# First attention of an eight-layer kernel: score maxima dealt one at a time by a time table, and the first three half groups with the logarithm added on TensorE

## The chip, the cores and the metric

One core of one Trainium2 chip runs the whole program. The metric is device microseconds of one launch; the median over runs is compared. The program is one launch of eight layers in sequence, and only the first of them, an attention, is touched here.

## The reference, cut to what matters

The input is 2 x 1024 tokens of 128 features. Four blocks follow, each of an attention and a feed-forward layer with layer norms ahead of them. The changed layer is the first attention:

```python
qkv = hidden_states @ w_attn + b_attn            # 16 heads of 8
scores = einsum('bhqd,bhkd->bhqk', q, k) * 8 ** -0.5
mask[q, k] = -log(q_minus_k_distance + 1) below the diagonal, -inf above it
attn = softmax(scores + mask, axis=-1)
out = einsum('bhqk,bhkd->bhqd', attn, v) @ w_proj + b_proj
```

(The two middle lines are shortened.) The rest of the program keeps its code.

## The kernel before, in words

The attention works in 8 **units**: a batch of 1024 tokens and 4 of its 16 heads. A unit goes through its scores twice.

The first pass finds the row maxima. Its scores have queries on partitions; they are cut into 24 pieces ("far" and "near", 512 to 128 keys wide, for two pairs of heads), and each piece has two single jobs, one for each head of the pair (`e` 0 and 1): a matmul with 48 rows of contraction (`scores_by_query`, L581), which puts the scores into one of three PSUM banks (`MAX_BANKS = 3`), and a step of VectorE that reads the bank (`maximum`: L795 for far, L799 for near). The head `e` uses rows from 64·e on of the PE array. A job's matmul waits until the job three before it has left its bank. So there are 48 jobs in a unit. When all 48 are in, VectorE splits the maxima into three bf16 parts (`split_maxima`, L809 to L815), TensorE turns them (`turn_maxima`, L588), ScalarE copies them (L727), and small DMAs put them beside the queries.

The second pass has keys on partitions. It is cut into 12 **groups** of 512 to 128 queries, and each group into two **halves** of two heads: 24 halves in a unit, 192 in all. For a half TensorE computes two scores with the maxima in them (L604), ScalarE takes the exponential (L714), and the weight 1 / (distance + 1) is put on in one of two ways. In a half that GpSimd takes (the set `BY_POOL`) it multiplies the exponentials by a table (L515), and on the diagonal TensorE adds a small mask (L616). In any other half TensorE adds the logarithm of that table to the scores, with four matmuls of 128 rows (L611, L612), and GpSimd does nothing. 128 of the 192 halves go to GpSimd. Three groups later, at the end of an odd half, the group is multiplied with the values (`times_v`, L633).

All engines follow one list (`schedule`). It is keyed by half: in a half stand, in this order, its scores and exponentials, then the jobs of the first pass that were dealt to it (they belong to the next unit), then `times_v` of three groups before. Unit 0's first pass stands ahead of everything, and so do the first 4 pieces of unit 1 (`FIRST_OF`). The other pieces are dealt to halves by `pieces_at`. The window for the pieces of unit u (`window`) ends ten halves before unit u begins; at that half, number 14 of its unit, the split is placed behind the jobs of that half, and `turn_maxima` one half later. `shares` fills `BY_POOL` by a running account of GpSimd's time.

Before the change a piece is dealt whole, both jobs into one half, and the dealing takes `2 * width + 300` for the time of a half and `2 * piece_width + 150` for that of a piece.

Of the kernel before, what the change touches and what calls it, by code (L numbers as in the profile page):

```python
# [13 lines left out]
ALU = mybir.AluOpType  # L14
ACT = mybir.ActivationFunctionType
AX = mybir.AxisListType

P = 128
# [5 lines left out]
TPC = CH // P  # L24
# [200 lines left out]
def l0_attn(nc, m, A, sem, sb, norm):  # L225
# [6 lines left out]
    UNITS = B * G  # L232
# [5 lines left out]
    STACKED = HD * len(SLOTS_Q)  # L238
    HALF = 64
    LONG = STACKED + 3  # L240
    SCALE = HD ** -0.5
    BUFS, RING, LAG = 3, 6, 3
    MAX_BANKS = 3
# [8 lines left out]
    before = sb("l0a_before", [P, CH + P], BF16)  # L252
    parts = sb("l0a_parts", [P, 3, 2, 2 * CH], BF16)
    vones = sb("l0a_vones", [P, NT, H, HD + 1])
    qs = sb("l0a_qs", [P, BUFS, 2, S], BF16)
# [49 lines left out]
    NG = len(GROUPS)  # L305
# [11 lines left out]
    def width(n):  # L317
        qc, kt = GROUPS[n]
        return min(CH, P * (kt + 1) - CH * qc)

    def piece_width(n):
        kind, i, _ = PIECES[n]
        return S - i * P - CH if kind == "far" else min(CH, S - i * P)

    HALVES = 2 * NG

    def window(u):
        return (0, HALVES - 10) if u == 1 else ((u - 1) * HALVES - 10, (u - 1) * HALVES + HALVES - 10)

    FIRST_OF = {1: 4}

    def pieces_at():
        at = {}
        for u in range(1, UNITS):
            first, end = window(u)
            span = [2 * width(h // 2 % NG) + 300 for h in range(first, end)]
            cost = [2 * piece_width(n) + 150 for n in range(NP)]
            cost = cost[FIRST_OF[u]:] if u in FIRST_OF else cost  # L340
            n = spent = gone = 0
            for h, t in zip(range(first, end), span):
                gone += t
                while n < len(cost) and (spent + cost[n] / 2) * sum(span) <= gone * sum(cost):
                    at.setdefault(h, []).append((u, n + NP - len(cost)))
                    spent += cost[n]
                    n += 1
            assert n == len(cost)
        return at

    PIECES_AT = pieces_at()

    def diagonal(n):
        qc, kt = GROUPS[n]
        return kt // TPC == qc
# [6 lines left out]
    def shares():  # L362

        by_pool, pool, gone = set(), 0.0, 0.0
        for h in range(UNITS * HALVES):
            n = h // 2 % NG
            k = 2 * width(n)
            gone += 1.75 * k
            if h == ROOTS_AT:  # L370
                pool += 2600
            if pool + (1500 if diagonal(n) else 0) <= gone and h < LAST_BY_POOL:
                by_pool.add(h)
                pool += 80 + 2.25 * k
        return by_pool

    BY_POOL = shares()
    POOL_COUNT = list(itertools.accumulate(h in BY_POOL for h in range(UNITS * HALVES)))

    def schedule():  # L380

        yield from (("max", 0, n) for n in range(NP))
        yield from ((what, 0, 0) for what in ("split", "turn_max", "take_max"))
        yield from (("max", 1, n) for n in range(FIRST_OF[1]))
        due = {}
        for u in range(UNITS):
            for n in range(NG):
                for p in range(2):
                    at = 2 * (u * NG + n) + p
                    due.setdefault(at, []).append(("exp", u, (n, p)))  # L390
        for at, pieces in PIECES_AT.items():
            due[at] += [("max", u, n) for u, n in pieces]
        for u in range(UNITS):
            for n in range(NG):
                at = 2 * (u * NG + n)
                due.setdefault(at + 2 * LAG + 1, []).append(("times_v", u, n))
                if n in LAST:
                    for what, late in (("take_num", 2), ("turn_num", 3)):
                        due.setdefault(at + 2 * LAG + late, []).append((what, u, LAST.index(n)))
                    due.setdefault(at + 2 * LAG + 4, []).insert(0, ("divide", u, LAST.index(n)))  # L400
            if u:
                for what, late in (("split", 0), ("turn_max", 1)):
                    due.setdefault(window(u)[1] + late, []).append((what, u, 0))
                due.setdefault(window(u)[1] + 2, []).insert(0, ("take_max", u, 0))
        for c in range(EARLY):
            at = window(UNITS - 1)[1] + 6 + c
            due[at].append(("turn_o", UNITS - 1, c))
            due[at + 1].append(("take_o", UNITS - 1, c))
            due[at + 3].append(("project", UNITS - 1, c))
            due[at + 4].append(("add", UNITS - 1, c))  # L410
            due[at + 12].append(("normalise", UNITS - 1, c))
        for n in range(PREPARED):
            due[PREPARE_AT + 2 * n].append(("prepare", 0, n))
        for at in sorted(due):
            yield from due[at]
# [128 lines left out]
    def tensor(pe, following):  # L544
# [21 lines left out]
                pe.wait_ge(*FREED[job])  # L566
            return BANK[job]

        def scores_by_query(u, n):

            kind, i, pair = PIECES[n]
            k = u * NP + n
            if n == 0:
                pe.wait_ge(stack_in[u % BUFS], STACK * (u // BUFS + 1))
            wd = piece_width(n)
            first = S - wd if kind == "far" else i * P
            for e in range(2):
                rows = slice(HALF * e, HALF * e + STACKED)
                if 2 * k + e >= MAX_BANKS:
                    pe.wait_ge(max_set, 2 * k + e - MAX_BANKS + 1)  # L580
                nc.tensor.matmul(m.ps[:, (2 * k + e) % MAX_BANKS, 0:wd], qs[rows, u % BUFS, pair, i * P:(i + 1) * P],  # L581
                                      ks[rows, u % BUFS, pair, first:first + wd], start=True, stop=True).then_inc(a_mm, 1)

        def turn_maxima(u, _):
            pe.wait_ge(nparts_set, u + 1)
# [165 lines left out]
    def vector(dve, following):  # L751
# [32 lines left out]
        dve.wait_ge(m.ln_xnT, norm.value(NC - 1))  # L784
        nc.vector.memset(m.ps[:, 7, :], 0.0).then_inc(cleared, 1)

        def maximum(u, n):
            kind, i, pair = PIECES[n]
            k = u * NP + n
            wd = piece_width(n)  # L790
            for e in range(2):
                h, scores = 2 * pair + e, m.ps[:, (2 * k + e) % MAX_BANKS, 0:wd]
                dve.wait_ge(a_mm, 2 * k + e + 1)
                if kind == "far":
                    nc.vector.tensor_reduce(negrest[:, h, i:i + 1], scores, AX.X, ALU.max, negate=True).then_inc(max_set, 1)  # L795
                    continue
                if i < TPC:
                    dve.wait_ge(max_set, 2 * (u * NP + NTH["far", i, pair]) + e + 1)
                nc.vector.tensor_tensor_reduce(out=scores, in0=scores, in1=before[:, 0:wd], scale=-1.0,  # L799
                                               scalar=negrest[:, h, i:i + 1] if i < TPC else 3e38, op0=ALU.add, op1=ALU.min,  # L800
                                               accum_out=negmax[:, u % 2, h, i:i + 1]).then_inc(max_set, 1)

        def split_maxima(u, _):
            dve.wait_ge(max_set, 2 * NP * (u + 1))
# [2008 lines left out]
```

## Time and profile before

| | |
|---|---|
| median of 3 runs | 1056.29 us (1056.2 to 1058.47) |
| profiled execution | 1055.35 us, of it span 1053.5 us |
| PE, weight loads, VectorE, ScalarE, GpSimd busy | 894.2, 606.9, 633.0, 464.4, 520.5 us |
| mean granted clock of TensorE | 0.901 |
| scores of the first half (L604) | from 64.43 us |
| scores of the last unit | from about 334.1 us on |

The profile's span begins with the first instruction and ends with the last one. A busy share is that of an engine over the whole span, so it says little of one stage: the attention's second pass, with the first pass of the next unit in it, fills 64 to 366 us. In a timeline, `x2` on a matmul row is two matmuls, and the duration is that of both together; a matmul's modelled end lies some 0.2 us after its last column went in, so the start of the next row shows better when PE was free.

### The profile page before, as it was taken

How to read it: one execution, taken by the hardware profiler on the slowest of the kernel's cores; microseconds unless marked ns; L12 is line 12 of the kernel's file. 1: busy time of each engine (PE TensorE's matmuls, PEld its weight loads, DVE VectorE, ACT ScalarE, POOL GpSimd, SP SyncE).
4: the chain of work that ended last, by engine and by line, in shares of the span. 5: the costliest groups of instructions: out<-in, count | busy, mean ns of one | idle time of the engine just before them, and what ended most of it. 6: DMA issues, size and time to landing. Idle time of an engine off the chain costs nothing. (4 is left out here: it accounts for less than half of the span.)

```text
span 1053.5 us, 18106 instructions
## 1 busy us (share of the span) xinstructions
PE 894.2 (85%) x6388; PEld 606.9 (58%) x6388; DVE 633.0 (60%) x1768; ACT 464.4 (44%) x1119; POOL 520.5 (49%) x504
## 2 busy tenths in 40 slices
PE   5689999999999987577997999995999995499992
PEld 3123334333334466454665889994885765399982
DVE  6987777777773456766786657874005555543334
ACT  5145565566566644253114747764533231042220
POOL 3646986897897823732223435555100011266661
PEclk9559989999999999676999889997999997699996
DMA  6800111011000000010000000302000000266664
GB/s 202 242 2 7 26 32 25 8 32 32 2 1 2 1 17 8 16 41 1 1 2 1 21 11 21 139 1 81 1 1 1 1 21 21 97 219 219 211 221 131
DMA packets 38751, 55.78 MB, mean 53 GB/s; under 512 B 7066, under 2 KB 26146, under 8 KB 38534
## 3 DMA queue, kind: packets, MB, share of 16 engines
q1 hardware_dynamic: 36154, 49.50, 15.6%
q0 software_dynamic: 2496, 5.12, 1.6%
q8 instruction: 52, 0.85, 0.3%
q14 instruction: 37, 0.30, 0.1%
q10 hardware_dynamic: 12, 0.01, 0.0%
HBM read 43.47 MB, written 10.94 MB: 52 GB/s over the span
## 5 line engine op out<-in xcount | busy, mean ns | idle before, releaser
L515 POOL TENSOR_TENSOR arena<-arena 128x1024 f32<-128x1024 f32 (+3 forms) x100 | 195.6, 1990 | 38.1 <-ACT arena L714 38.1
L799 DVE CUSTOM_DVE_ANT_0 ps<-ps,arena 128x512 f32<-128x512 f32 (+3 forms) x256 | 148.6, 639 | 48.7 <-PE ps L581 48.1
L714 ACT ACTIVATE arena<-ps 128x512 f32<-128x512 f32 (+3 forms) x320 | 137.6, 489 | 87.7 <-PE ps L612 59.8
L581 PE MATMUL ps<-arena 48*128 48x512 bf16 (+3 forms) x384 | 104.5, 371 | 25.4 <-DVE arena L799 13.7
L156 POOL TENSOR_SCALAR vareps<-meanvar 128x4 f32<-128x4 f32 x32 | 8.2, 257 | 172.1 <-DVE meanvar L103 171.0
L581 PEld LDWEIGHTS ps<-arena 48*128 48x128 bf16 x384 | 28.5, 95 | 93.3 <-DVE arena L799 52.2
L2280 PE MATMUL ps<-arena 128*128 128x128 f32 x624 | 77.5, 278 | 0.0
L604 PE MATMUL ps<-arena 51*128 51x512 bf16 (+3 forms) x384 | 74.7, 348 | 0.6 <-ACT arena L727 0.2
L2280 PEld LDWEIGHTS ps<-arena 128*128 128x128 f32 x624 | 74.1, 195 | 0.0
L633 PE MATMUL ps<-arena 128*9 128x512 f32 (+3 forms) x640 | 66.7, 493 | 0.6 <-POOL arena L515 0.4
L795 DVE TENSOR_REDUCE arena<-ps 128x1 f32<-128x512 f32 (+3 forms) x128 | 55.8, 484 | 18.0 <-PE ps L581 17.5
L515 POOL TENSOR_TENSOR xnT<-xnT,arena 128x1024 f32<-128x1024 f32 (+1 forms) x28 | 52.6, 1897 | 27.4 <-ACT xnT L714 27.4
L1595 PEld LDWEIGHTS ps<-arena 128*128 128x128 f32 x512 | 63.3, 194 | 2.8
L1595 PE MATMUL ps<-arena 128*128 128x128 f32 x512 | 63.3, 278 | 0.0
L2446 DVE TENSOR_TENSOR arena<-ps,arena 128x512 f32<-128x512 f32 x39 | 27.0, 692 | 57.8 <-PE ps L2280 57.0
L604 PEld LDWEIGHTS ps<-arena 51*128 51x128 bf16 x384 | 20.4, 94 | 67.1 <-ACT arena L714 31.2
L2240 POOL DMA_INDIRECT expert_rows<-arena x39 | 38.6, 990 | 40.0 <-ACT arena L2328 39.3
L2227 POOL DMA_INDIRECT arena<-token_rows,arena x39 | 38.1, 976 | 40.1 <-DVEq L2428 28.2
L2314 ACT ACTIVATE arena<-ps 128x512 f32<-128x512 f32 x39 | 23.3, 597 | 71.0 <-PE ps L2280 71.0
L202 PE MATMUL ps<-ident,xn 128*128 128x128 f32 x128 | 24.8, 332 | 33.2 <-ACT xn L123 21.1
L123 ACT ACTIVATE xn<-x,shift,rstd 128x128 f32<-128x128 f32 x92 | 37.5, 482 | 33.6 <-POOL shift L165 33.6
L1646 ACT ACTIVATE arena<-arena 128x128 f32<-128x128 f32 x128 | 37.9, 297 | 31.0 <-DVE arena L1769 31.0
(349 smaller groups left out, 2061.5 us busy)
## 6 DMA issues: line engine op xcount, KB each, us to landing
arena<-in_L_ffn_w SPq DMA_DIRECT2D x39, 512.0 KB, 3.7
arena<-scratch SPq DMA_DIRECT2D x32, 192.0 KB, 3.9
arena<-in_L_ffn_w SPq DMA_DIRECT2D x16, 256.0 KB, 3.4
scratch<-arena SPq DMA_DIRECT2D x12, 256.0 KB, 2.9
arena<-expert_rows SPq DMA_DIRECT2D x8, 256.0 KB, 4.5
scratch<-arena SPq DMA_DIRECT2D x4, 384.0 KB, 3.2
scratch<-arena SPq DMA_DIRECT2D x12, 128.0 KB, 2.9
x<-in_x SPq DMA_DIRECT2D x4, 256.0 KB, 4.3
```

Source lines behind the costliest of these rows:

```text
L515: nc.gpsimd.tensor_tensor(e, e, weight[:, at:at + k].unsqueeze(1).broadcast_to([P, 2, k]), ALU.mult).then_inc(weighed, 1)
L581: nc.tensor.matmul(m.ps[:, (2 * k + e) % MAX_BANKS, 0:wd], qs[rows, u % BUFS, pair, i * P:(i + 1) * P], ks[rows, u % BUFS, pair, first:fir ...
L604: mm = nc.tensor.matmul(m.ps[:, bank, 0:wd], ks[rows, u % BUFS, p, kt * P:(kt + 1) * P], qs[rows, u % BUFS, p, CH * qc:CH * qc + wd], star ...
L633: mm = nc.tensor.matmul(m.ps[PAD * h:PAD * h + HD + 1, 7, 0:wd], vones[:, b * TB + kt, u % G * GH + h, :], probs(u * NG + n)[:, h, 0:wd], ...
L714: nc.scalar.activation(probs(g)[:, 2 * p + e, 0:wd], m.ps[:, BANK[h, e], 0:wd], ACT.Exp, scale=SCALE).then_inc(exps, 1)
L795: nc.vector.tensor_reduce(negrest[:, h, i:i + 1], scores, AX.X, ALU.max, negate=True).then_inc(max_set, 1)
L799: nc.vector.tensor_tensor_reduce(out=scores, in0=scores, in1=before[:, 0:wd], scale=-1.0, scalar=negrest[:, h, i:i + 1] if i < TPC else 3e ...
L1595: mm = nc.tensor.matmul(m.ps[:, 4 + n % 2, j * P:(j + 1) * P], hT[:, n % 2, f, j * P:(j + 1) * P], w2c[:, e % 2, f, :], start=False, stop= ...
L1646: ins = nc.scalar.activation(square[:, j, :], z[:, n % 3, j, :], ACT.Square, accum_out=ss[:, n % 4, j:j + 1])
L2227: nc.gpsimd.indirect_dma_start(xg[:, s % RING, :], None, m.token_rows, bass.IndirectOffsetOnAxis(ap=token_i[:, s:s + 1], axis=0),).then_in ...
L2240: nc.gpsimd.indirect_dma_start(m.expert_rows, bass.IndirectOffsetOnAxis(ap=target_i[:, s:s + 1], axis=0), y[:, s % RING, :], None,).then_i ...
L2280: mm = nc.tensor.matmul(m.ps[:, 2 * (s % 2) + half, f * P:(f + 1) * P], w_up[:, s % WBUFS, at + f * P:at + (f + 1) * P], xgT[:, s % 2, :], ...
```

## The change

Three things change, all in the first attention.

1. The jobs of the first pass are dealt singly: `PIECES_AT` now holds (piece, e), and `scores_by_query` and `maximum` handle one job. The order of the jobs stays.
2. The dealing goes by a table of times in nanoseconds, `time_of_half` for what a half takes and `time_of_piece` for what a job takes on VectorE. `pieces_at` moves behind `shares`, as it asks which halves GpSimd takes.
3. `FIRST_BY_LOG = 3`: GpSimd takes no half below number 3, and the window of unit 1's jobs begins at half 3, so the first three halves hold no job.

```diff
+    FIRST_BY_LOG = 3
     def window(u):
-        return (0, HALVES - 10) if u == 1 else ((u - 1) * HALVES - 10, (u - 1) * HALVES + HALVES - 10)
+        return (FIRST_BY_LOG, HALVES - 10) if u == 1 else ((u - 1) * HALVES - 10, (u - 1) * HALVES + HALVES - 10)
...
-            span = [2 * width(h // 2 % NG) + 300 for h in range(first, end)]
-            cost = [2 * piece_width(n) + 150 for n in range(NP)]
...
-            if pool + (1500 if diagonal(n) else 0) <= gone and h < LAST_BY_POOL:
+            if pool + (1500 if diagonal(n) else 0) <= gone and FIRST_BY_LOG <= h < LAST_BY_POOL:
...
+    def time_of_half(h):
+        n = h // 2 % NG
+        k = width(n)
+        t = 2 * (20 + 0.42 * k)
+        if h not in BY_POOL:
+            t += 100 + 4 * 0.46 * k
+        elif diagonal(n):
+            t += 200
+        if h % 2:
+            t += 200 + 1.65 * width((h // 2 - LAG) % NG)
+        if any((h - 2 * LAG - 4) % HALVES == 2 * m for m in LAST):
+            t -= 500
+        return t
+    def time_of_piece(n):
+        return 50 + 1.15 * piece_width(n) if PIECES[n][0] == "far" else 140 + 1.05 * piece_width(n)
+    def pieces_at():
+        at = {}
+        for u in range(1, UNITS):
+            first, end = window(u)
+            jobs = [(n, e) for n in range(FIRST_OF.get(u, 0), NP) for e in range(2)]
+            span = [time_of_half(h) for h in range(first, end)]
+            cost = [time_of_piece(n) for n, _ in jobs]
+            k = spent = gone = 0
+            for h, t in zip(range(first, end), span):
+                gone += t
+                while k < len(jobs) and (spent + cost[k] / 2) * sum(span) <= gone * sum(cost):
+                    at.setdefault(h, []).append((u, jobs[k]))
+                    spent += cost[k]
+                    k += 1
...
-        def scores_by_query(u, n):
+        def scores_by_query(u, at):
+            n, e = at
...
-            for e in range(2):
-                rows = slice(HALF * e, HALF * e + STACKED)
-                if 2 * k + e >= MAX_BANKS:
-                    pe.wait_ge(max_set, 2 * k + e - MAX_BANKS + 1)
...
+            rows = slice(HALF * e, HALF * e + STACKED)
+            if 2 * k + e >= MAX_BANKS:
+                pe.wait_ge(max_set, 2 * k + e - MAX_BANKS + 1)
```

`maximum` loses its loop over `e` in the same way.

## Rows read from the trace of the kernel before

**Rows 1.** Unit stretches: us; PE, PEld, DVE, ACT, POOL busy (x); PEclk, DMA, GB/s

```profile
64.40:106.00 41.60, 38.51 (x235) 13.47 (x234) 32.05 (x100) 22.08 (x51) 30.11 (x16) 0.84 0.03 9
106.00:142.40 36.40, 33.93 (x262) 13.12 (x258) 27.67 (x88) 22.27 (x51) 31.72 (x18) 1.00 0.10 21
142.40:182.70 40.30, 38.26 (x262) 14.51 (x258) 28.70 (x91) 22.20 (x51) 31.84 (x17) 0.87 0.10 22
182.70:220.60 37.90, 35.10 (x262) 13.53 (x260) 29.06 (x91) 23.25 (x54) 31.57 (x17) 0.95 0.11 25
...
295.70:334.10 38.40, 35.55 (x266) 15.07 (x262) 20.21 (x70) 23.10 (x53) 32.25 (x17) 0.96 0.01 2
```

**Rows 2.** Line L581, 106 to 142.4 us: PE's idle time until what (us, times)

```profile
  DVE arena L799: 5.6, 13
  DVE arena L795: 2.3, 7
```

**Rows 3.** Timeline at the start of unit 5: start us, us, engine, line, operation [idle before]

```profile
258.07 0.38 PE L581 MATMUL ps<-arena 48*128 48x512 bf16 x2
258.29 0.44 PE L604 MATMUL ps<-arena 51*128 51x512 bf16 x2
258.49 0.76 DVE L799 CUSTOM_DVE_ANT_0 ps<-ps,arena 128x512 f32<-128x512 f32 x1 [0.20 <-PE ps L581]
259.17 0.14 DVE L799 DVE_READ_ACCUMULATOR2_ANT arena<- 128x1 f32 x1
...
259.37 0.28 PE L581 MATMUL ps<-arena 48*128 48x256 bf16 x1 [0.58 <-DVE arena L799]
```

**Rows 4.** Timeline of one half with the logarithm, in unit 0 and in unit 5

```profile
70.82 0.81 PE L604 MATMUL ps<-arena 51*128 51x512 bf16 x2
...
73.57 0.61 PE L581 MATMUL ps<-arena 48*128 48x512 bf16 x2
...
271.77 0.39 PE L604 MATMUL ps<-arena 51*128 51x512 bf16 x2
...
273.24 0.39 PE L581 MATMUL ps<-arena 48*128 48x512 bf16 x2
```

**Rows 5.** Timeline from 64 us on: the first halves, and the split of unit 1

```profile
64.43 0.60 PE L604 MATMUL ps<-arena 51*128 51x512 bf16 x2
...
65.80 1.94 DVE L795 TENSOR_REDUCE arena<-ps 128x1 f32<-128x384 f32 x4
...
66.23 4.66 POOL L515 TENSOR_TENSOR xnT<-xnT,arena 128x1024 f32<-128x1024 f32 x2 [17.23 <-ACT xnT L714]
...
92.40 0.54 DVE L809 CAST arena<-arena 128x32 bf16<-128x32 f32 x1
...
93.50 0.30 DVE L815 TENSOR_TENSOR arena<-arena 128x32 bf16<-128x32 f32 x1
```

**Rows 6.** Stretch of unit 1: length, VectorE busy on L795 alone, then on L799 alone

```profile
106.00:142.40 36.40, 7.00 (x16) 1.00 0.10 21
...
106.00:142.40 36.40, 19.12 (x64) 1.00 0.10 21
```

**Rows 7.** Timeline around the split in unit 5

```profile
281.39 1.22 DVE L809 CAST arena<-arena 128x32 bf16<-128x32 f32 x1
281.80 0.23 PE L604 MATMUL ps<-arena 51*128 51x128 bf16 x2
...
282.55 0.23 PE L604 MATMUL ps<-arena 51*128 51x128 bf16 x2
...
283.17 0.30 DVE L815 TENSOR_TENSOR arena<-arena 128x32 bf16<-128x32 f32 x1
...
283.31 0.39 PE L581 MATMUL ps<-arena 48*128 48x512 bf16 x2
...
283.73 1.29 DVE L795 TENSOR_REDUCE arena<-ps 128x1 f32<-128x512 f32 x2 [0.25 <-PE ps L581]
...
284.49 0.61 PE L588 MATMUL ps<-arena 128*12 128x128 bf16 x8
```

More of the change, by code:

```diff
@@ L326, in l0_attn @@
     HALVES = 2 * NG
+    FIRST_BY_LOG = 3
     def window(u):
-        return (0, HALVES - 10) if u == 1 else ((u - 1) * HALVES - 10, (u - 1) * HALVES + HALVES - 10)
+        return (FIRST_BY_LOG, HALVES - 10) if u == 1 else ((u - 1) * HALVES - 10, (u - 1) * HALVES + HALVES - 10)
     FIRST_OF = {1: 4}
[L334 to L337, printed above, removed]
-            span = [2 * width(h // 2 % NG) + 300 for h in range(first, end)]
-            cost = [2 * piece_width(n) + 150 for n in range(NP)]
[L340 to L351, printed above, removed]
     def diagonal(n):
@@ L377, in l0_attn @@
     BY_POOL = shares()
+    def time_of_half(h):
[27 more added lines that the diff above has]
+                    k += 1
+            assert k == len(jobs)
+        return at
+    PIECES_AT = pieces_at()
     POOL_COUNT = list(itertools.accumulate(h in BY_POOL for h in range(UNITS * HALVES)))
     def schedule():
-        yield from (("max", 0, n) for n in range(NP))
+        yield from (("max", 0, (n, e)) for n in range(NP) for e in range(2))
         yield from ((what, 0, 0) for what in ("split", "turn_max", "take_max"))
-        yield from (("max", 1, n) for n in range(FIRST_OF[1]))
+        yield from (("max", 1, (n, e)) for n in range(FIRST_OF[1]) for e in range(2))
         due = {}
@@ L567, in free_bank @@
             return BANK[job]
-        def scores_by_query(u, n):
+        def scores_by_query(u, at):
+            n, e = at
             kind, i, pair = PIECES[n]
             k = u * NP + n
-            if n == 0:
+            if n == 0 and e == 0:
                 pe.wait_ge(stack_in[u % BUFS], STACK * (u // BUFS + 1))
@@ L576, in scores_by_query @@
             first = S - wd if kind == "far" else i * P
-            for e in range(2):
-                rows = slice(HALF * e, HALF * e + STACKED)
-                if 2 * k + e >= MAX_BANKS:
-                    pe.wait_ge(max_set, 2 * k + e - MAX_BANKS + 1)
-                nc.tensor.matmul(m.ps[:, (2 * k + e) % MAX_BANKS, 0:wd], qs[rows, u % BUFS, pair, i * P:(i + 1) * P],
-                                      ks[rows, u % BUFS, pair, first:first + wd], start=True, stop=True).then_inc(a_mm, 1)
+            rows = slice(HALF * e, HALF * e + STACKED)
+            if 2 * k + e >= MAX_BANKS:
+                pe.wait_ge(max_set, 2 * k + e - MAX_BANKS + 1)
+            nc.tensor.matmul(m.ps[:, (2 * k + e) % MAX_BANKS, 0:wd], qs[rows, u % BUFS, pair, i * P:(i + 1) * P],
+                             ks[rows, u % BUFS, pair, first:first + wd], start=True, stop=True).then_inc(a_mm, 1)
         def turn_maxima(u, _):
@@ L785, in vector, with maximum @@
         nc.vector.memset(m.ps[:, 7, :], 0.0).then_inc(cleared, 1)
-        def maximum(u, n):
+        def maximum(u, at):
+            n, e = at
             kind, i, pair = PIECES[n]
@@ L790, in maximum @@
             wd = piece_width(n)
[L791 to L801, printed above, removed]
+            h, scores = 2 * pair + e, m.ps[:, (2 * k + e) % MAX_BANKS, 0:wd]
+            dve.wait_ge(a_mm, 2 * k + e + 1)
+            if kind == "far":
+                nc.vector.tensor_reduce(negrest[:, h, i:i + 1], scores, AX.X, ALU.max, negate=True).then_inc(max_set, 1)
+                return
+            if i < TPC:
+                dve.wait_ge(max_set, 2 * (u * NP + NTH["far", i, pair]) + e + 1)
+            nc.vector.tensor_tensor_reduce(out=scores, in0=scores, in1=before[:, 0:wd], scale=-1.0,
+                                           scalar=negrest[:, h, i:i + 1] if i < TPC else 3e38, op0=ALU.add, op1=ALU.min,
+                                           accum_out=negmax[:, u % 2, h, i:i + 1]).then_inc(max_set, 1)
         def split_maxima(u, _):
```

## The prediction

> **What bounds the kernel now.** I first cut the trace into one stretch for each unit of the attention, from the scores of its first half to those of the next unit's first half [rows 1]. The reader is to see that no engine is full: in unit 1 (106.0 to 142.4 us) PE is busy 33.93 of 36.40 us, GpSimd 31.72, VectorE 27.67, ScalarE 22.27. PE works its list in order, so what matters is what it waits for inside that order. Second view: the waits of the first pass's matmuls (L581) in the same stretch [rows 2]. PE stood idle 5.6 + 2.3 = 7.9 us there until VectorE had left a bank. Third view: the timeline at a unit's start [rows 3]. Two jobs of one piece go in at 258.07 and the next scores at 258.29, so both took 0.22 us of PE together. VectorE reads the first from 258.49, 0.42 us after it went in, and is ready for the next at 259.17, 0.68 us later; the matmul that needs the freed bank starts at 259.37, 0.20 us after that, with 0.58 us of idle PE ahead of it. So a job that is the fourth in a row costs PE most of a VectorE step, and what stands behind it in PE's list, `times_v` and the next scores, waits too. The attention lies on the path in full: every later layer starts from its output, so I carry a gain or loss in it through to the end one to one. I work against the profiled execution, 1055.35 us with a span of 1053.5 us.
>
> **Part 1: the first three halves.** Their logarithm moves to PE, their maxima go to later halves, and GpSimd gives up three multiplications there and takes three more at halves 4, 8 and 9. A half with the logarithm takes PE 73.57 - 70.82 = 2.75 us at the lower granted clock and 273.24 - 271.77 = 1.47 us at the full one [rows 4]. In unit 0 the granted clock is still at the lower level at first (its mean there is 0.84 [rows 1]); denser work on PE may bring the full level sooner, so three halves take between 2.75 + 2 x 1.47 = 5.7 us and 3 x 2.75 = 8.3 us. VectorE pays for that: today it runs straight on into unit 1's maxima at 65.80 and begins the split at 92.40 [rows 5]; afterwards it has nothing to do until half 3 brings jobs, at 64.43 + 5.7 or + 8.3, and 0.22 + 0.42 = 0.64 us for scores and arrival [rows 3]. The 40 jobs left for halves 3 to 13 are then its work: 48 jobs of a unit take 7.00 + 19.12 = 26.1 us [rows 6], the 8 jobs of the first four pieces, all 512 wide, 4 x 0.65 + 4 x 0.68 = 5.3 of that [rows 3, 7], which leaves 20.8 us. The end falls between 70.8 + 20.8 = 91.6 us and 73.4 + 20.8 = 94.2 us where VectorE never starves. I take the middle, 92.9, and 1.0 us of starving behind `times_v`: 93.9 against 92.40, **+1.5 us**, with -1 and +3.5 as the ends. GpSimd's multiplications are hidden: nine halves in a row, at most 4.66 / 2 = 2.33 us each, from about 71 us on end near 92 us, and group 5, the last of them, is first asked for in half 17. If unit 0 became 4 us shorter that cover would be gone. The tables for the logarithm are there in time, since GpSimd's queue had run dry 17.23 us before 66.23 us [rows 5].
>
> **Part 2: the split behind the next unit's first job.** I worked the two dealings out from the code. In the old one half 14 of a unit gets no job, so on VectorE the split follows the unit's last maximum at once: in unit 5 it runs from 281.39 to 283.47, and PE turns the parts at 284.49 with nothing late [rows 7]. In the new one half 14 of units 0 to 5 gets one job of the next unit, 512 wide, and within a half jobs stand ahead of the split. VectorE then waits for PE to reach half 14: its scores and logarithm last until 282.55, the job is read 0.42 us later (as 283.31 and 283.73 show for the jobs of half 15) and takes 1.29 / 2 = 0.65, so the split begins at 283.6 and, with the 1.4 us that it took from 92.40 to 93.80 [rows 5] or the 2.08 here, ends at 285.0 to 285.7. PE is at `turn_maxima` by 284.7 at the latest, and behind its wait in PE's queue stand the scores of half 16 and all that follows. That is 0.3 to 1.0 us of new waiting, I take 0.65, six times: **+4 us**, between 0 (if a slow stretch of PE hides it) and +6.
>
> **Part 3: jobs that stand alone.** Two jobs with different `e` run side by side on PE [rows 3]. Dealt singly, 74 halves of units 1 to 6 hold an odd number of jobs (14, 16, 10, 12, 16 and 6), so one of them goes in alone and fills the slot that two shared. For the widest that slot is 0.22 us, so each odd half costs half a slot, 0.11 us: 74 x 0.11 = 8.1 us. In eight of them the lone job is of `e` = 1 and only scores follow, so its partner in the next half can still share a slot: 8 x 0.22 = 1.8 us back. Narrower jobs take less, so I put the rest, 6.3, at **+5.5 us**, between 0 (where PE waits anyhow) and 8. The Trainium skill, in "TensorE: Matmul & The Clock Gate", Part 3 on packing small matmuls, has the rule that matmuls in different row groups run at once in the array; it speaks against this part of the change. The trace agrees, with two jobs in 0.22 us; by the rule alone the price of the lone jobs would be the full 8.1 us.
>
> **Part 4: crowding against relief.** The time table gives more jobs to halves that are long for PE. Halves 2 to 4, where now 4, 2 and 2 jobs stand, mostly get one, and three banks are enough for that. But inside a half the jobs come after the logarithm and ahead of `times_v`. Four or more jobs in one half meet now three times in each of units 1 to 6 (always exactly four); afterwards unit 1 has halves of 4, 6, 6 and 4, units 2 and 5 have 4, 4, 5, 5 and 4, and unit 4 has 4, 6 and 6. Jobs past the third in their half were 3 a unit; they become 8, 7, 5, 7, 7 and 5, or 21 more in six units. At 0.4 to 0.68 us for each they would cost 8 to 14 us. The relief: of 7.9 us idle in a unit [rows 2] I expect a fourth to a third to go, as the pairs at halves 2, 3, 4 and 7 stop waiting, 2.0 to 2.6 us a unit or 12 to 16 us. I see no reason to favour either and take **0**; the ends are +10 and -12.
>
> **The sum.** 1.5 + 4 + 5.5 + 0 = +11 us on the profiled execution: 1055.35 + 11 = 1066.4. The median of the runs lies 0.9 us above that execution, so the prediction is 1067 us.
>
> **The rivals.**
> *Relief wins (faster).* The place is halves 0 to 7 and 9 to 13 of units 1 to 6. If the even dealing takes away half of PE's idle time for VectorE instead of a third, and crowded halves drain while PE has other work, a unit gains 3.95 us: 6 x 3.95 = 23.7, and with the 11 us of parts 1 to 3 the sum is -13, about 1044 us. For it: 7.9 us idle a unit is there to be had, and GpSimd's 31.7 us [rows 1] leaves room for it. Against it: jobs behind a logarithm cannot start before it ends. It decides from a net relief of 11 / 6 = 1.8 us a unit on.
> *The clock.* Unit 1 ran at the full granted clock in 36.40 us; unit 2 at a mean of 0.87 in 40.30; unit 3 at 0.95 in 37.90, and units 4 to 6 are like it (the last, at 0.96, took 38.40) [rows 1]. If units 2 to 6 lost it, they would gain 3.9 us once and some 1.5 us four times, about 9.7, and the time would be 1057. If instead each of six units had one more such stretch, +1.5 x 6 = +9, or 1076. Which way it goes no row of before decides.
> *It does not do what it says.* PE's list has slack at these places, so parts 2 and 3 hide in waits that are there anyway, and part 1 breaks even: 1056 us.
>
> **How the numbers follow.** The sum with its own spread (1060 to 1073): 0.54. Relief wins, near 1044: 0.17. The clock better, near 1057: 0.09, and worse, near 1076: 0.10. Nothing, 1056: 0.10. About 0.2%, or 2.1 us, is what a measurement can tell from no change. Slower takes the sum, the worse clock and some half of the better one: 0.69. The same takes the last rival and the rest of the better clock: 0.14. Faster is 0.17. The range runs from 1053, which leaves relief out, to 1078, which takes in the worse clock and the upper ends of parts 1 and 4 in part.
>
> **What would show it.** In the trace after: half 3's scores between 70 and 73 us; the split of unit 1 (L809) near 94 us and behind a read of 512 in each of units 0 to 5, with PE waiting for L815 ahead of L588; lone L581 rows of about 0.22 us between scores; PE idle for VectorE about as long as now, but in fewer and longer waits. The prediction is wrong if PE's idle time for VectorE falls below 6 us a unit, or if units 2 to 6 all run at the granted clock of unit 1.

## The result and the profile after

The changed kernel takes 1079.61 us (median of 10 runs, 1073.68 to 1083.2) beside 1060.01 us for the kernel before (10 runs, 1056.2 to 1064.19): a ratio of 1.0182, interval [1.0154, 1.0209]. It is slower, as forecast, and lies 1.6 us above the upper end of the range. The profiled execution of after took 1073.67 us, span 1071.9 us, 18.4 us more than the profiled one of before (span 1053.5 us). Line numbers of the attention are 21 higher in the new file: L602 are the jobs' scores, L625 the scores of a half, L632 and L633 the logarithm, L654 `times_v`, L820 and L816 the maxima, L830 to L836 the split, L609 `turn_maxima`.

The page after, busy times and granted clock in 40 slices (tenths):

```profile
PE 906.6 (85%) x6392; PEld 612.5 (57%) x6392; DVE 633.9 (59%) x1768; ACT 463.5 (43%) x1119; POOL 520.4 (49%) x504
PEclk9565999999999999778899789997999996599996
```

No engine has more instructions to do; PE is busy 906.6 us instead of 894.2 as more of its work ran at the lower granted clock. The stretches of the units after, in the columns of [rows 1]:

```profile
64.75:117.45 52.70, 49.64 (x242) 16.46 (x242) 33.23 (x103) 22.22 (x51) 30.97 (x17) 0.67 0.02 7
117.45:157.17 39.72, 35.06 (x263) 13.23 (x260) 28.48 (x89) 22.18 (x51) 31.24 (x16) 1.00 0.09 20
157.17:195.36 38.19, 34.80 (x263) 13.23 (x260) 28.09 (x90) 21.97 (x51) 31.78 (x16) 1.00 0.10 22
195.36:233.68 38.32, 34.65 (x262) 13.05 (x258) 28.03 (x91) 22.92 (x54) 31.99 (x17) 1.00 0.11 25
233.68:274.50 40.82, 35.97 (x260) 13.58 (x257) 28.33 (x88) 22.24 (x51) 31.47 (x17) 0.96 0.08 18
274.50:312.70 38.20, 34.81 (x262) 13.23 (x259) 28.09 (x90) 21.96 (x51) 31.76 (x16) 1.00 0.09 17
312.70:350.01 37.31, 34.41 (x262) 14.52 (x259) 20.33 (x67) 22.82 (x53) 31.80 (x16) 1.00 0.01 2
```

Of the 18.4 us, unit 0 holds 52.70 - 41.60 = 11.1. Units 1 to 6 take 232.6 us together (350.01 - 117.45) against 228.1 before, +4.5; 0.3 lies ahead of unit 0 and the last 2.5 behind unit 6. What follows unit 6 is work that the change does not touch; it took 719.4 us in this trace of before and 723.7 in a second one (below), beside 721.9 here, so these 2.5 us can't be put down to the change. The +4.5 flatters the change: before, units 2 to 6 ran at means of 0.87 to 0.96, after nearly all at 1.00. Unit 1, at 1.00 in both, went from 36.40 to 39.72.

Inside unit 0, the same columns:

```profile
64.75:70.90 6.15, 6.15 (x21) 3.19 (x22) 1.51 (x6) 2.74 (x6) 0.00 (x0) 0.66 0.00 1
70.90:76.40 5.50, 4.14 (x22) 1.08 (x21) 4.93 (x14) 5.08 (x11) 3.74 (x2) 0.94 0.01 1
76.40:93.50 17.10, 16.85 (x71) 4.08 (x71) 11.26 (x35) 5.34 (x12) 16.00 (x8) 0.52 0.00 1
...
97.00:110.50 13.50, 13.50 (x67) 4.64 (x66) 5.78 (x16) 4.66 (x11) 4.86 (x3) 0.52 0.01 2
```

The first three halves take 6.15 us, and the granted clock rises in them. It then falls again: from 76.40 on TensorE runs near its lower level (1.2 of 2.4 GHz) for 17 us, with PE busy 16.85 us of them and VectorE 11.26. There PE sets the pace, not VectorE. The same holds from 97.00 to 110.50. PE's idle time in unit 0 is what it was before (52.70 - 49.64 = 3.1 us and 41.60 - 38.51 = 3.1): the 11.1 us stand in its busy time. The timeline of unit 0 shows what it costs:

```profile
70.88 0.39 PE L625 MATMUL ps<-arena 51*128 51x512 bf16 x2
71.47 1.95 DVE L816 TENSOR_REDUCE arena<-ps 128x1 f32<-128x384 f32 x4 [5.21 <-PE ps L602]
...
78.02 1.89 PE L654 MATMUL ps<-xnT,arena 128*9 128x512 f32 x8
...
100.73 0.69 DVE L816 TENSOR_REDUCE arena<-ps 128x1 f32<-128x512 f32 x1 [3.26 <-PE ps L602]
101.34 0.23 DVE L830 CAST arena<-arena 128x32 bf16<-128x32 f32 x1
...
140.82 1.05 PE L654 MATMUL ps<-arena 128*9 128x512 f32 x8
```

VectorE waits 5.21 us for the first job. Eight matmuls of `times_v` take 1.89 us in the low stretch and 1.05 at the full clock (the last row, from unit 1). The split of unit 1 starts at 101.34 instead of 92.40 [rows 5]. VectorE was through with unit 1's jobs at 97.5; the read at 100.73 is the job of unit 2 that now stands ahead of the split, and VectorE waited 3.26 us for it.

A crowded half in unit 1 (number 5: the logarithm, and now six jobs instead of four), PE and VectorE:

```profile
121.94 0.88 PE L625 MATMUL ps<-arena 51*128 51x512 bf16 x2
...
123.87 0.44 PE L602 MATMUL ps<-arena 48*128 48x512 bf16 x3
124.30 0.76 DVE L820 CUSTOM_DVE_ANT_0 ps<-ps,arena 128x512 f32<-128x512 f32 x1 [1.57 <-PE ps L602]
...
125.17 0.73 PE L602 MATMUL ps<-arena 48*128 48x128 bf16 x3 [0.86 <-DVE arena L820]
125.83 0.41 PE L654 MATMUL ps<-arena 128*9 128x128 f32 x8
...
126.17 0.39 PE L625 MATMUL ps<-arena 51*128 51x512 bf16 x2
```

From 121.94 to 126.17 the half takes 4.23 us, against 114.69 - 111.92 = 2.77 before. VectorE is idle 1.57 us behind the logarithm; then three jobs fill the three banks, the fourth waits for VectorE, and PE stands for 0.86 us. Each engine waits for the other in turn.

The split with a job ahead of it, in unit 1 (to be set beside [rows 7]), and the wait behind it:

```profile
142.18 0.39 PE L602 MATMUL ps<-arena 48*128 48x512 bf16 x1
...
142.60 0.69 DVE L816 TENSOR_REDUCE arena<-ps 128x1 f32<-128x512 f32 x1 [1.25 <-PE ps L602]
...
143.21 0.42 DVE L830 CAST arena<-arena 128x32 bf16<-128x32 f32 x1
...
143.47 1.05 PE L654 MATMUL ps<-arena 128*9 128x512 f32 x8
...
144.20 0.30 DVE L836 TENSOR_TENSOR arena<-arena 128x32 bf16<-128x32 f32 x1
...
144.55 0.43 PEld L609 LDWEIGHTS ps<-arena 128*12 128x12 bf16 x8 [0.96 <-DVE arena L836]
144.55 0.61 PE L609 MATMUL ps<-arena 128*12 128x128 bf16 x8
```

PEld stands for TensorE's weight loads, PE for its matmuls. The wait of 0.96 us is one of the weight loads; the matmuls of `times_v` ran from 143.47 to 144.52, and those of `turn_maxima` follow at 144.55, so PE lost nothing here. The view of waits over units 1 to 6 (us, times, the longest):

```profile
PEld ps L609 <- DVE arena L836: 6.4, 6, 1.8
PE ps L609 <- DVE arena L836: 1.3, 2, 0.8
```

The two rows overlap in time and are not to be added. The weight loads wait in all six units, the matmuls in two only: 0.8 us in unit 4 and 0.5 in unit 6, where no job stands in half 14. In unit 0 the matmuls didn't wait for it either. Before, the weight loads waited 0.3 us once and the matmuls never.

The idle time of TensorE ahead of the jobs in unit 1, by what ended it (us, times), where [rows 2] has 5.6 and 2.3:

```profile
  DVE arena L820: 7.7, 15
  DVE arena L816: 1.3, 2
```

This view adds the weight loads' idle time to that of the matmuls. It gives 9.0 us instead of 7.9 in unit 1; over units 1 to 6 it is 47.3 us in 104 waits, where before has 47.7 in 120. The matmuls' own share over the same units, before (L581) and after (L602):

```profile
PE ps L581 <- DVE arena L799: 8.8, 25, 0.6
PE ps L581 <- DVE arena L795: 2.2, 8, 0.3
...
PE ps L602 <- DVE arena L820: 11.2, 29, 0.9
...
PE ps L602 <- DVE arena L816: 3.3, 10, 0.4
```

It rose from 11.0 to 14.5 us instead of falling. The matmuls also waited 2.5 us for ScalarE's copy ahead of turning finished numerators (L663), 0.3 before (L642), a wait that no part of the sum counted.

### The profile page after: what moved, and what is told of

Read it like the earlier page. It is cut to its first block and busy times, and to the rows that moved or that the text cites. A ratio compares the mean times of both kernels' runs of the same rounds, so it can differ in the third digit from the quotient of the medians.

```text
span 1071.9 us, 18114 instructions
## 1 busy us (share of the span) xinstructions
PE 906.6 (85%) x6392; PEld 612.5 (57%) x6392; DVE 633.9 (59%) x1768; ACT 463.5 (43%) x1119; POOL 520.4 (49%) x504
## 5 line engine op out<-in xcount | busy, mean ns | idle before, releaser
L537 POOL TENSOR_TENSOR arena<-arena 128x1024 f32<-128x1024 f32 (+3 forms) x102 | 200.2, 1996 | 62.0 <-ACT arena L735 61.7
L820 DVE CUSTOM_DVE_ANT_0 ps<-ps,arena 128x512 f32<-128x512 f32 (+3 forms) x256 | 150.2, 638 | 49.0 <-PE ps L602 48.1
L602 PE MATMUL ps<-arena 48*128 48x512 bf16 (+3 forms) x384 | 108.5, 369 | 27.5 <-DVE arena L820 15.3
L625 PE MATMUL ps<-arena 51*128 51x512 bf16 (+3 forms) x384 | 82.3, 344 | 3.2 <-ACT arena L748 1.5
L602 PEld LDWEIGHTS ps<-arena 48*128 48x128 bf16 x384 | 28.4, 95 | 88.6 <-DVE arena L820 47.8
L816 DVE TENSOR_REDUCE arena<-ps 128x1 f32<-128x512 f32 (+3 forms) x128 | 56.3, 484 | 33.0 <-PE ps L602 32.7
L654 PE MATMUL ps<-arena 128*9 128x512 f32 (+3 forms) x640 | 70.7, 519 | 0.6 <-POOL arena L537 0.4
L625 PEld LDWEIGHTS ps<-arena 51*128 51x128 bf16 x384 | 21.5, 94 | 76.2 <-ACT arena L735 31.6
L537 POOL TENSOR_TENSOR xnT<-xnT,arena 128x1024 f32<-128x1024 f32 (+1 forms) x26 | 48.0, 1867 | 19.2 <-ACT xnT L735 19.2
```

The source lines that it names most:

```text
L537: nc.gpsimd.tensor_tensor(e, e, weight[:, at:at + k].unsqueeze(1).broadcast_to([P, 2, k]), ALU.mult).then_inc(weighed, 1)
L625: mm = nc.tensor.matmul(m.ps[:, bank, 0:wd], ks[rows, u % BUFS, p, kt * P:(kt + 1) * P], qs[rows, u % BUFS, p, CH * qc:CH * qc + wd], star ...
L654: mm = nc.tensor.matmul(m.ps[PAD * h:PAD * h + HD + 1, 7, 0:wd], vones[:, b * TB + kt, u % G * GH + h, :], probs(u * NG + n)[:, h, 0:wd], ...
```

## The experiments

A ratio is against runs of the kernel before on the same chip. The length of a unit is read from its profiled execution, with the mean granted clock behind it. "After" is the changed kernel.

**Which part of the change.** *Without the logarithm at the start*, the rest as in after:

```diff
-    FIRST_BY_LOG = 3
+    FIRST_BY_LOG = 0
```

> The changed kernel without its third part: GpSimd takes halves 0 to 2 again and unit 1's jobs are dealt from half 0 on; single dealing by the time table stays in all units. After the change unit 0 (first scores of unit 0 to those of unit 1) took 52.7 us against 41.6 before, and units 1 to 6 together 232.5 against 228.1. Theory C (clock): unit 0 is long because 40 jobs in 11 halves leave PE waiting, so the granted clock stays at its lower level; with 14 halves the clock is as before, unit 0 takes 41 to 45 us, units 1 to 6 about 232, and the kernel is 0.3 to 0.8% slower than before. Theory L (logarithm): the three halves themselves and the idle VectorE put unit 0 back by 5 us and more; the same figures here, so this run tells C and L only from S. Theory S (single dealing): singly dealt jobs are what costs, in unit 0 too; unit 0 stays above 48 us and the kernel is 1.2% slower or more.

1076.74 us, 1.0162 [1.0086, 1.0238]; unit 0 49.98 us (0.68). Single jobs by the table carry most of the cost by themselves, and slow unit 0 too.

*The logarithm at the start alone*, in the kernel before:

```diff
-        return (0, HALVES - 10) if u == 1 else ...
+        return (3, HALVES - 10) if u == 1 else ...
-            if pool + (1500 if diagonal(n) else 0) <= gone and h < LAST_BY_POOL:
+            if pool + (1500 if diagonal(n) else 0) <= gone and 3 <= h < LAST_BY_POOL:
```

> The kernel before with only the third part of the change: halves 0 to 2 take the logarithm on PE and hold no jobs; pieces are dealt in pairs by the old table, into halves 3 to 13 for unit 1. C: the same 40 jobs in 11 halves, so PE waits as much and the clock is low in unit 0; unit 0 takes 48 to 53 us, units 1 to 6 as before, the kernel is 0.7 to 1.2% slower than before. L: unit 0 takes 46 to 50 us. S: unit 0 within 2 us of before (41.6), the kernel within 0.3% of before.

1063.79 us, 1.0047 [1.0011, 1.0083]. Its stretch of unit 0:

```profile
63.97:113.38 49.41, 44.09 (x241) 15.89 (x240) 32.00 (x100) 22.20 (x51) 30.53 (x17) 0.76 0.03 8
```

Unit 0 is 7.8 us longer than before, more than the +3.5 that Part 1 allowed. The two parts do not add up in unit 0 (8.4 and 7.8 alone, 11.1 together): in all three its mean clock is lower (0.68, 0.76 and 0.67, against 0.84).

*Jobs of unit 1 from half 0 again*, the logarithm kept:

```diff
-        return (FIRST_BY_LOG, HALVES - 10) if u == 1 else ...
+        return (0, HALVES - 10) if u == 1 else ...
```

> The changed kernel, but unit 1's jobs are dealt from half 0 on (12 of them into halves 0 to 2) while these three halves keep the logarithm on PE. C: VectorE is fed from the start and PE has dense work there, the clock comes up early and is kept for longer than in the changed kernel; unit 0 takes 42 to 46 us. L: the three halves still cost PE their logarithm; unit 0 takes 48 us or more. S: unit 0 takes 48 us or more as well.

1081.86 us, 1.0225 [1.0164, 1.0286]; unit 0 52.33 (0.66). Giving VectorE its three halves back gains nothing: its idle start is not what makes unit 0 long.

**Within the single dealing.** *Single jobs by the old times:*

```diff
-            span = [time_of_half(h) for h in range(first, end)]
-            cost = [time_of_piece(n) for n, _ in jobs]
+            span = [2 * width(h // 2 % NG) + 300 for h in range(first, end)]
+            cost = [piece_width(n) + 75 for n, _ in jobs]
```

> The changed kernel with jobs dealt singly but by the old times (2 x width + 300 for a half, width + 75 for a job), so the halves hold 1 to 4 jobs, 78 halves of units 1 to 6 an odd number, and half 14 one. Lone jobs: as many stand alone, so units 1, 2 and 5 stay at 39.3, 38.0 and 38.0 or more. Crowding: hardly a half holds more than 3, so unit 1 falls to 37.5 and units 2 and 5 to 37.0 or less. Split: no change from it.

1069.95 us, 1.014 [1.0074, 1.0207]. Units 1 and 5 at the full clock went from 39.72 to 37.60 and from 38.20 to 37.12; unit 6, at 1.00 in both too, didn't gain (37.31 and 37.41). The table costs 1 to 2 us in the first two.

*Both jobs of a piece in one half, the table kept:*

```diff
-            jobs = [(n, e) for n in range(FIRST_OF.get(u, 0), NP) for e in range(2)]
+            jobs = list(range(FIRST_OF.get(u, 0), NP))
...
-                    at.setdefault(h, []).append((u, jobs[k]))
+                    at.setdefault(h, []).extend((u, (jobs[k], e)) for e in range(2))
```

> The changed kernel with the time table kept, but both jobs of a piece dealt into the same half (no half holds an odd number of jobs; halves of 4 and 6 stay, and half 14 of most units holds none). The run without the third part was still 1.6% slower than before, so the single dealing by the table is the larger cost; three theories of what in it. At the full granted clock unit 1 takes 36.4 us before and 39.7 after, units 2 and 5 take 36.4 (seen in the run with the logarithm alone) and 38.2. Lone jobs: unit 1 falls to 38.3 or less, units 2 and 5 to 37.0 or less, the kernel gains 6 us or more on the changed one. Crowding: 4 to 6 jobs behind a logarithm and ahead of times_v are what costs; unit 1 stays above 38.7, units 2 and 5 above 37.3, the gain is under 5 us. Split: half 14 is empty again in most units, so 0.3 to 0.9 us a unit go.

1077.23 us, 1.0196 [1.0134, 1.0258]. Unit 5, at the full clock in both, beside 38.20 in after:

```profile
278.25:316.68 38.43, 34.48 (x262) 13.38 (x260) 29.38 (x90) 21.87 (x51) 31.66 (x16) 1.00 0.08 16
```

Without a single lone job the unit is no shorter: PE is busy 0.33 us less than in after and idle 0.56 us longer. Pairs crowd a little otherwise (halves of 4, 4, 4, 6 and 4 jobs, in after 4, 4, 5, 5 and 4, seven jobs past the third in both), so this doesn't price a lone job by itself; it shows that taking the lone jobs away doesn't take the cost away.

*The split ahead of the jobs of its half:*

```diff
-                for what, late in (("split", 0), ("turn_max", 1)):
-                    due.setdefault(window(u)[1] + late, []).append((what, u, 0))
+                due.setdefault(window(u)[1], []).insert(0, ("split", u, 0))
+                due.setdefault(window(u)[1] + 1, []).append(("turn_max", u, 0))
```

> The changed kernel with the split of the maxima placed ahead of the jobs of half 14 on VectorE (one line of the schedule moved). In the changed kernel PE waits 0.8 to 2.6 us a unit for L836 (the split's last step) ahead of turning the maxima, which it did not before. Split: these waits go and units 1 to 5 lose 0.5 to 1.0 us each, the kernel 3 to 6 us. Lone jobs and crowding: the wait goes but another takes its place, units 1 to 5 lose under 0.3 us each.

1080.08 us, 1.0199 [1.013, 1.0269]. The wait for the split in units 1 to 6, where only the weight loads still have one:

```profile
PEld ps L609 <- DVE arena L836: 2.1, 3, 1.1
```

The stretches of units 1, 4 and 6:

```profile
117.39:156.91 39.52, 34.90 (x263) 13.30 (x260) 28.58 (x89) 22.18 (x51) 31.22 (x16) 1.00 0.10 21
...
235.63:275.61 39.98, 35.95 (x261) 13.41 (x258) 28.00 (x87) 22.14 (x51) 31.43 (x17) 0.95 0.06 14
...
318.12:354.90 36.78, 34.22 (x262) 14.60 (x260) 19.59 (x64) 22.82 (x53) 31.77 (x16) 1.00 0.01 2
```

Of the weight loads' 6.4 us of waiting 2.1 are left. Where only they had waited, unit 1 gains 0.2 us (39.72 to 39.52) and unit 2 nothing (38.19 to 38.17). Where the matmuls had waited 0.8 and 0.5 us, unit 4 gains 0.8 (40.82 to 39.98, at 0.96 and 0.95) and unit 6 0.5 (37.31 to 36.78). In these four units the matmuls' own waits give the price.

*At most three jobs in a half for units 2 to 7*, the surplus one half earlier:

```diff
+            for h in range(end - 1, first, -1) if u > 1 else ():
+                mine = at.get(h, [])
+                at[h] = mine[-3:]
+                at[h - 1] = at.get(h - 1, []) + mine[:-3]
```

> The changed kernel with no more than three jobs in a half for units 2 to 7: what exceeds three goes to the half before. Unit 0 and its clock are untouched (52 to 53 us), unit 1 gets new jobs only in its second half and is nearly untouched. Dealing in pairs by the time table had left unit 5 at 38.4 us at the full clock (38.2 in the changed kernel, 36.4 in the old order), so lone jobs are out. Crowding: with three banks for three jobs the units at the full clock fall to 37.3 us or less (2, 3 and 5), and 4 falls below 39. If it is not crowding but the table's uneven dealing between groups, they stay at 37.8 or more.

1066.23 us, 1.0079 [1.005, 1.0107]. Units 0, 1 and 5:

```profile
64.40:113.93 49.53, 45.54 (x241) 16.07 (x241) 33.06 (x103) 22.19 (x51) 30.83 (x17) 0.76 0.03 7
113.93:150.81 36.88, 34.24 (x262) 13.24 (x259) 28.00 (x89) 22.10 (x51) 31.24 (x16) 1.00 0.11 22
...
264.00:301.18 37.18, 34.66 (x262) 13.27 (x258) 28.63 (x90) 21.93 (x51) 31.75 (x16) 1.00 0.09 17
```

In the units that ran at 1.00 in both, a cap of three (as many as there are banks) takes 2.84, 0.36, 1.02 and 0.55 us away (units 1, 3, 5 and 6), 1.2 on average or, carried over to all six, some 7 us. That isn't the pattern that was expected: unit 1, whose halves hold the jobs of units 2 and 3, gained most, and unit 3 stayed at 37.96, on the side of the rival. Still, crowding is the largest cost of the dealing by the table that a run shows. And by the code 102 halves of units 1 to 6 hold an odd number of jobs here, 74 in after: more lone jobs, and shorter units. Unit 0's instructions are those of after and still take 49.53 us here, at a mean clock of 0.76 instead of 0.67.

*Single jobs by the old times, with the split first* (the two edits above together):

> Single dealing by the old times, as in an earlier run of this study, now with the split placed ahead of half 14's jobs. That earlier run took, at the full granted clock, 37.6 us in unit 1, 38.1 in unit 4 and 37.1 in unit 5, where the old order of pairs takes 36.4, 35.8 and 36.4. Lone jobs: these stay at 37.4, 37.8 and 36.9 or more. Split: they fall to 36.7, 36.6 and 36.5 or less.

1069.05 us, 1.0098 [1.0055, 1.014]. Unit 4, at the full clock, went from 38.06 in the run with the old times alone to

```profile
232.75:269.81 37.06, 34.21 (x260) 13.04 (x258) 27.66 (x88) 22.25 (x51) 31.96 (x18) 1.00 0.09 22
```

so here the wait for the split cost 1.0 us; the matmuls' own wait for it had been 0.8. Against 35.76 for the old dealing at the full clock (below) 1.3 us stay, which lone jobs and their order share.

*One piece in each half for units 2 to 7*, the old dealing for unit 1, the split first, no logarithm at the start (the core of the edit):

```diff
+            if u == 1:
+                ...
+            else:
+                span, cost = [1] * len(span), [1] * NP
+                jobs = jobs[::2]
```

> What the three theories would build: the dealing of before for unit 1 (no logarithm first), for units 2 to 7 one whole piece in every half (48 jobs in 24 halves, two each, none alone, none crowded), and the split ahead of half 14's jobs. Not more than three banks are ever asked for in a half. Lone jobs and crowding together: units 2 to 5 at the full clock take 36.4 us or less as before, unit 6 some 2 us less than before at the same clock, and the kernel is 0 to 4 us faster than the kernel before. If instead the old dealing was fitted to the halves' length, units 2 to 5 take 37 us or more and the kernel is slower than before.

1077.06 us, 1.0196 [1.0127, 1.0265]; unit 2 39.82 us (0.96). From unit 1 on no half has more than two jobs, and it is no better: a theory of crowding alone fell here. Short halves then get as many jobs as long ones. (Units 1 to 6 ran at means of 0.84 to 0.96 here, so a part of the loss is clock.) What helps is a cap, not equal counts.

**The clock.** *Each matmul of the 40 jobs of unit 1 issued twice*, so that PE is busier in unit 0:

```diff
+            for again in range(2 if u == 1 and n >= FIRST_OF[1] else 1):
+                mm = nc.tensor.matmul(...)
+            mm.then_inc(a_mm, 1)
```

> The changed kernel with the matmul of each of unit 1's 40 jobs in unit 0 issued twice into the same bank (the first result is overwritten by the same values). That is 40 matmuls more, some 6 us of PE at the full granted clock and 12 at the lower one, most of it where PE waits for VectorE. C: the denser PE keeps or regains the full clock within halves 3 to 13, and unit 0 falls from 52.7 to 44 to 50 us although it holds more work. L and S: the clock is only a companion, the extra matmuls come on top or hide in waits; unit 0 takes 52 to 58 us.

1080.06 us, 1.0223 [1.0161, 1.0285]. A stretch of its unit 0:

```profile
71.00:93.70 22.70, 21.07 (x141) 6.59 (x139) 19.36 (x63) 11.38 (x24) 20.56 (x10) 0.99 0.00 1
```

With added work unit 0 became 3.6 us shorter, 49.14 at 0.82. So the clock in unit 0 is worth microseconds. The profiled execution didn't gain, since what follows unit 6 took 725.0 us here and 721.9 in after.

*The same for units 0 and 1 in full:*

> The changed kernel with all first-pass matmuls of units 0 and 1 issued twice. Issuing only the 40 jobs inside unit 0 twice had cut the low clock there from 36 to 18 us and unit 0 from 52.7 to 49.1 us, with some 5 us of added work in it. C: with the clock up before 64 us the low stretch shrinks further, unit 0 takes 38 to 46 us, added work included. Rival: unit 0 stays at 48 us or more.

1082.08 us, 1.0203 [1.0137, 1.027]; unit 0 53.55 (0.72). The expected 38 to 46 us failed: doubled matmuls don't reliably bring the higher level.

*In the kernel before, the matmuls of unit 0's first pass and of the first four pieces of unit 1 issued twice*, all ahead of the second pass:

> The kernel before with each matmul of unit 0's first pass, and of unit 1's first eight jobs, issued twice into the same bank: 56 matmuls more between 32 and 64 us, where PE waits for VectorE at the lower granted clock. Over nine kernels so far unit 0 took 35 us plus half of the time that its clock was low (before: 41.6 with some 14 us low; the changed one: 52.7 with some 36). Theory C (clock): denser PE ahead of the second pass brings the full clock before 64 us, the second pass of unit 0 then takes 35 to 38 us, and the kernel is 2 to 6 us faster than before. Rival: the clock is only a companion of PE's waits; unit 0 stays at 41 us or more, the first pass gets longer by up to 5 us, and the kernel is slower.

1054.23 us, 0.9978 [0.9944, 1.0011], not to be told from no change. Its first pass of unit 0, and unit 4:

```profile
33.00:64.00 31.00, 28.58 (x110) 7.28 (x107) 27.46 (x87) 2.07 (x2) 14.55 (x8) 0.50 0.52 148
...
218.38:254.14 35.76, 33.34 (x262) 12.66 (x258) 27.73 (x88) 22.26 (x51) 32.17 (x19) 1.00 0.10 21
```

The clock didn't rise early, and unit 0 took 42.76 us (0.78), where 35 to 38 had been expected. By chance or not, units 1 to 6 all ran at 1.00 here, in 219.0 us together: the old dealing's price at the full clock. So the low stretches of before cost 228.1 - 219.0 = 9.1 us.

*Both kernels unchanged, traced once more:*

> The kernel before, unchanged, for a second trace of the same program. If the stretches of low granted clock follow the program alone, unit 0 takes 41.6 us and units 2 to 6 take 40.3, 37.9, 37.3, 37.8 and 38.4 within 0.3 us each, and low stretches stand where they stood. If they fall differently from one execution to the next, some of these units move by 1 us or more with the share of their time at the low clock.

> The changed kernel, unchanged, for a second trace. If the clock follows the program alone, unit 0 takes 52.7 us again. Three kernels with the logarithm first gave 49.5 us at 25 us of low clock and 53.0 at 36, about 0.3 us for each us; if the low stretches vary, unit 0 takes 49 to 54 us, in step with them, and other units move by 1 us or more.

Before, 1059.61 us, has unit 2 as in [rows 1]:

```profile
142.42:182.68 40.26, 38.21 (x262) 14.51 (x259) 28.68 (x90) 22.20 (x51) 31.82 (x17) 0.87 0.10 20
```

After, 1083.80 us, units 0, 1 and 2:

```profile
64.92:118.03 53.11, 49.80 (x241) 16.60 (x241) 33.22 (x103) 22.50 (x51) 30.94 (x17) 0.67 0.02 6
118.03:160.22 42.19, 37.59 (x263) 14.05 (x260) 28.64 (x89) 22.29 (x51) 31.33 (x16) 0.92 0.09 19
160.22:202.81 42.59, 39.03 (x263) 14.46 (x260) 28.52 (x91) 22.29 (x51) 31.73 (x16) 0.88 0.13 28
```

In these two traces before repeats every unit to 0.1 us, and differs by 4.3 us behind unit 6. After doesn't repeat its units: units 1 to 6 take 241.7 us this time, 9.1 more than in the first trace, and each unit that grew shows a lower clock (0.92, 0.88, 0.92 and 0.95 in units 1 to 4). The first trace of after was a lucky one, and the median is 6 us above it. Like for like the units grew by 13.6 us both ways: 232.6 - 219.0 with hardly a low stretch in either, 241.7 - 228.1 with some in both. In whole runs the two kernels stay apart too: at a mean granted clock of 0.897, after took 1073.67 to 1074.07 us in three runs, before 1054.82 to 1060.0 in nine on three chips, some 16 us apart.

## Why the prediction missed

It said slower, and so it is, and its main reason is seen in the traces: PE works in order, has three banks, and waits for VectorE. The size was short: +11 on the profiled execution, where +18.4 came (15.9 of it up to the end of unit 6), and a median just above the range.

**Part 1 is the step that failed.** It put unit 0's loss at +1.5 us, at most +3.5, since the jobs in halves 3 to 13 were taken for VectorE's work, which would end between 91.6 and 94.2 us if it never starved, with 1.0 us of starving allowed. Measured: +11.1. The start was read rightly: three halves in 6.13 us (foreseen 5.7 to 8.3), and VectorE idle for 5.21. But then VectorE starved: from 76.40 to 93.50 it was busy 11.26 of 17.10 us behind a PE at 16.85. Its jobs ended at 97.5, and the job ahead of the split held the split back to 101.34, where I had 93.9. I let the clock rise once and stay; the granted clock fell back. The run with the logarithm alone shows the same without the new dealing: +7.8 in unit 0. And the dealing had a price in unit 0 for which the sum had no term, since Parts 3 and 4 counted units 1 to 6 only: +8.4 without the logarithm. By the code five halves of unit 0 now hold 4, 5, 7, 4 and 8 jobs, where six held 4 each.

How much of unit 0's +11.1 is clock can only be estimated. At a mean clock c, the time at the lower level is 2 x (1 - c) x length: 34.8 us in after, 23.8 in the run with a cap of three, whose unit 0 has the same instructions; 3.17 us of length for 11.0 us is 0.29 us each. Before and its run with a doubled first pass, also alike in unit 0's second pass, have 13.3 and 18.8 us, and 1.16 us of length for 5.5 is 0.21. At these prices the 21.5 us that after has more than before are 4.5 to 6.2 us of clock, and the rest of the 11.1 is put down to the order of the work. That is an estimate from two pairs. The low mean in unit 0 itself is shown in both traces of after.

**Part 2** was right in kind and mis-sized. The job and the read of 512 ahead of the split came as described, but the wait ahead of `turn_maxima` mostly stood on the weight loads, while PE still worked on `times_v`. I had 0.65 us in each of units 0 to 5; the matmuls waited in one of these, 0.8 us in unit 4. Taken away, the wait gave back 0.2, 0.0 and 0.8 us in units 1, 2 and 4 of the changed kernel, and 1.0 in one unit under the old times. The term is nearer to its lower end, 0.

**Part 3** is not borne out at its size. It stood at +5.5 us, 0.9 a unit; with pairs and the same table nothing came back (38.43 against 38.20), and under the old times at most 1.3 us in one unit are left for it and for the order of the jobs. By its scale the 102 odd halves of the run with a cap of three would cost 7.6 us; its units 1 to 6 are only 5.0 above the old dealing at the full clock, and 1.8 of that are matmuls waiting for the split. The Trainium skill, in "TensorE: Matmul & The Clock Gate", Part 3 on packing small matmuls, has small matmuls in different row groups overlap. That the trace of before agrees stands in [rows 3]; that the overlap is worth the 8.1 us it would give here, no run shows.

**Part 4** was put at 0 between -12 and +10, and measured about +7 (1.2 us a unit from the cap of three). Its relief was sized from a wrong reading: the 7.9 us of [rows 2] hold the weight loads' idle time too. The matmuls' share was 1.6 us, and PE's whole idle time in that unit 36.40 - 33.93 = 2.5 us [rows 1], so a relief of 2.0 to 2.6 us a unit was hardly there to be had, and the 3.95 of the rival not at all. The matmuls' waits for VectorE rose instead, from 11.0 to 14.5 us in six units. It was the count of halves with four and more jobs, 21 more jobs past the third, that should have decided. Parts 2 to 4 together stood at +9.5 and the units grew by 13.6 like for like.

**The rivals.** Relief lost. The better clock was priced well (9.7 us; 9.1 by the old dealing at 1.00), and both of its patterns occur, in the same program: nearly no low stretch in one trace, four units with them in the other. I treated it as a property of the kernel that one trace could show. The mark by which the prediction is wrong if units 2 to 6 all run at the granted clock of unit 1 all but came true in the first trace, and unit 0, which I left out of this rival, is the unit with the most time at the lower level. The other signs named came true in part: the idle time ahead of the jobs stayed about as long, in fewer waits (104 for 120), but the split of unit 1 came 7 us later than named.

**What stays open:** what makes the clock fall back in unit 0, since busier PE kept it up to 93.70 us in one run and not in two others; and how the 1.3 us left over under the old times divide. No version here was shown to beat the kernel before.

## What to carry to other kernels

Where an in-order engine feeds another through n buffers, count what stands in one place of its list between two pieces of its fixed work: past n, both engines wait in turn, however well the total per time is balanced. Before a wait is priced, see which of an engine's queues stands in it: weight loads waited 6.4 us for the split at almost no cost while matmuls ran on, and the matmuls' own 0.8 and 0.5 us came back when it was taken away. And compare stretches at like granted clock, from more than one trace, before a few microseconds are put down to an edit.

## What the runs showed of the hardware that was not expected

The same program can have different low stretches of TensorE's clock from one trace to the next (units 1 to 6 of after: 232.6 and 241.7 us), while the two traces of before agree to 0.1 us a unit and differ by 4.3 us behind them. Over whole runs both vary: after from 1073.68 us at a mean granted clock of 0.897 to 1083.2 at 0.888, before (19 runs on one chip) from 1050.75 at 0.906 to 1063.2 at 0.892. A few microseconds of this kernel are the clock's, whatever the edit. The Trainium skill, in "TensorE: Matmul & The Clock Gate", Part 1 on the clock gate, says that the number of slow matmuls varies from run to run of one kernel; the traces of after agree.

A busy PE is not a fast PE: 28.58 of 31.00 us busy in the first pass of unit 0, with matmuls of 48 rows, and the granted clock stood at 0.50 all along; 13.50 of 13.50 us in after from 97.00 on, at a mean of 0.52. In after it fell near 76.40 us, behind a stretch of 5.50 us in which PE had been busy for 4.14.
